# First attention of a transformer kernel on 8 cores: four banks for maxima, three single banks for scores, another order of the steps

## The chip, the cores and the metric

The kernel runs on the 8 cores of one Trainium2 chip, four to a die. The time is device microseconds of the slowest core. A profile shows one execution, on the slowest of its cores (core 5 here), with TensorE (PE, and PEld for its weight loads), VectorE (DVE), ScalarE (ACT), GpSimd (POOL) and SyncE (SP, whose queue issues the DMAs).

## The reference

Two transformer layers on one sequence of 2048 rows of 256, each sublayer wrapped as `x = x + layernorm(f(layernorm(x)))`. The change lies in the first sublayer, causal attention with 16 heads of 16:

```python
qkv = jnp.einsum('bsd,od->bso', x, w_project)        # x: (1, 2048, 256)
q, k, v = ...                                        # 16 heads of 16
att = jnp.einsum('bhqd,bhkd->bhqk', q, k) / math.sqrt(HEAD_DIM)
att = jnp.where(causal, -1e9, att)
att = jax.nn.softmax(att, axis=-1)
out = jnp.einsum('bhqk,bhkd->bhqd', att, v)
return jnp.einsum('bsd,od->bso', out, w_out)
```

Behind it follow a gated feed-forward layer, a second attention (16 heads of 128) and a mixture of 64 experts with top 8. All 8 cores compute the first two sublayers whole; the second attention and the experts are done for two blocks of 128 rows per core.

## The kernel before

The first attention is three blocks, each ended by a barrier of all engines. `first_projections` norms x, projects it to q, k and v, and stores q and k to DRAM, each number split in a high and a low part (`split_qk`). `narrow_attention` does the attention, `output_rows` the output projection.

`narrow_attention` takes the heads in 8 pairs p. For a pair, slot p % 2 of `keys` and `queries` holds both heads, one on the partitions from 0 and one on those from 64: 48 rows of high and low parts, and for the scores two more rows, which hold the negated row maximum in two parts. So a score matmul gives score minus maximum, and Exp can follow without a bias. Twelve DMAs of 128 KB (`Operands.load`) fill a slot.

A unit k is a pair and a quarter qi of 512 query rows; 32 units. The steps of a unit are:

- X, a maximum: one matmul of 128 queries with up to 512 keys in one PSUM bank of the ring `n_M`, on the diagonal with two small matmuls that add the mask; VectorE reduces the bank to one column. 8 (qi + 1) per unit, 640 in all.
- R: TensorE transposes the unit's 8 columns of negated maxima, ScalarE takes the high part, VectorE the low one, and SP moves both with four DMAs of 2 KB (`queries<-n_rows`) under the queries. The first score of the unit waits for these rows.
- H and S, scores of 128 keys with the unit's queries: H for the head on the partitions from 64, S for the other. An X and an H or S that follow each other use different rows of the array and run side by side. ScalarE takes Exp of both in one instruction (L1247), POOL clears what lies above the diagonal.
- PV: four matmuls that add two key blocks of both heads to the output bank `n_O`. 160 in all. "Step" below is one double step: four scores (two key blocks, two heads), with PV of the double step that stands two before it.
- W, after a unit's last PV: ScalarE copies the output bank, TensorE adds and turns it with four matmuls into a bank of the ring `n_M`, and VectorE writes the rows divided by their sum over V, which the pair no longer needs.

All five engines walk the same list, `NarrowSteps.steps`, each in order, so that a wait of one instruction holds all that stands behind it on its engine. PSUM has 8 banks: 3 for the ring of X, R and W (RING), 4 for scores (two halves of two banks, H and S of one key block side by side), 1 for the output. Maxima run ahead of the scores: until[k] of them are due LEAD steps before unit k begins; before that they come at up to 6 a step while less than 4 s + 52 are done, and then 4 a step.

SP loads the operands of pairs 0 and 1 within `first_projections`, ahead of the last stores of q and k; those of a later pair all at once when the pair before it starts.

## Time and profile before

| | us |
|---|---|
| median of 3 runs (1339.16 to 1399.49) | 1350.69 |
| the profiled execution | 1346.11 |
| its span on core 5, the slowest | 1344.4 |
| spans of the 8 cores | 1329.8 to 1344.4 |
| VectorE begins with maxima on core 5 | 91.0 |
| last bank of the first attention written to V on core 5 | 602.5 |
| PE / DVE / ACT / POOL busy, share of the span | 83 / 61 / 48 / 18% |

The first attention takes about 510 of the 1344 us. The mean granted clock of the cores lies between 0.915 and 0.928; where the share is 1.00 the array has 2.4 GHz, at 0.50 it has 1.2. Matmuls that overlap are counted once as busy, and the end of each is modelled, so starts are the safer thing to read: the time from one start to the next is what an instruction took of its engine. A row of the timeline merges neighbours of one kind (x4), and the brackets give the idle time before it and what ended that.

### The profile page before, as it was taken

What the parts mean: (1) busy time and instruction counts of PE and PEld (TensorE: products, weight loads), DVE (VectorE), ACT (ScalarE), POOL (GpSimd) and SP (SyncE); (2) the same over time, 40 slices, a digit from 0 to 9 for tenths busy, and PEclk for the clock granted to TensorE, in tenths of its full rate; (3) what the DMA queues carried; (4) which work ended last, traced back from release to release, by engine and by line L of the source; (5) the groups of instructions that cost most, each with busy time, mean ns of one, the idle gap of its engine ahead of it and who ended that gap; (6) DMA issues with size and microseconds to landing.
All of it is one profiled execution on the core that took longest, in us unless ns stands there. A gap on an engine that the chain in (4) does not pass through costs nothing. (4 is left out here: it accounts for less than half of the span.)

```text
span 1344.4 us, 21240 instructions; the slowest of 8 cores (1329.8 to 1344.4 us)
## 1 busy us (share of the span) xinstructions
PE 1114.6 (83%) x7584; PEld 797.8 (59%) x7584; DVE 820.2 (61%) x1825; ACT 650.8 (48%) x1062; POOL 246.4 (18%) x279
## 2 busy tenths in 40 slices
PE   2926989999999999984699993589999999984886
PEld 2823434344444444434588873478888888874775
DVE  4335687778788787816555557455555555543786
ACT  3401465566666666674522236234435444344444
POOL 2010010101011110102100003242221321201664
PEclk9955698799999999997699996789999999996999
DMA  3891003033030312003110100210111101004840
GB/s 94 201 121 24 1 2 49 9 41 45 6 48 2 49 22 29 2 1 86 24 25 16 25 0 1 55 32 1 32 32 33 32 1 32 17 1 145 228 148 9
DMA packets 38419, 57.93 MB, mean 43 GB/s; under 512 B 9963, under 2 KB 30253, under 8 KB 35885
## 3 DMA queue, kind: packets, MB, share of 16 engines
q1 hardware_dynamic: 38317, 56.57, 19.9%
q8 instruction: 64, 1.05, 0.3%
q14 instruction: 38, 0.31, 0.1%
HBM read 47.57 MB, written 8.72 MB: 42 GB/s over the span
## 5 line engine op out<-in xcount | busy, mean ns | idle before, releaser
L1277 DVE TENSOR_REDUCE n_pieces<-n_M 128x1 f32<-128x512 f32 (+3 forms) x640 | 348.0, 602 | 66.1 <-PE n_M L1166 59.0
L1166 PE MATMUL n_M<-keys,queries 48*128 48x512 f32 (+2 forms) x640 | 246.3, 465 | 59.3 <-DVE n_pieces L1277 26.8
L1191 PE MATMUL n_S<-queries,keys 50*128 50x512 f32 (+2 forms) x640 | 235.2, 452 | 13.7 <-DMA queries<-n_rows 11.5
L1166 PEld LDWEIGHTS n_M<-keys,queries 48*128 48x128 f32 x640 | 117.4, 200 | 202.8 <-DVE n_pieces L1277 142.8
L1247 ACT ACTIVATE N<-n_S 128x1024 f32<-128x1024 f32 (+3 forms) x160 | 141.2, 898 | 76.3 <-PE n_S L1191 74.3
L1247 ACT ACTIVATE X<-n_S 128x1024 f32<-128x1024 f32 (+3 forms) x160 | 140.4, 900 | 77.9 <-PE n_S L1191 76.0
L1191 PEld LDWEIGHTS n_S<-queries,keys 50*128 50x128 f32 x640 | 108.2, 193 | 26.5 <-DMA queries<-n_rows 12.3
L1561 PE MATMUL w_O<-w_rowsH,w_ptH 128*128 128x256 f32 x320 | 96.2, 301 | 3.6 <-DVE w_ptL L1744 2.8
L1637 ACT CAST w_ptH<-w_TR 128x512 fp32r<-128x512 f32 x80 | 46.8, 585 | 103.9 <-PE w_TR L1544 103.9
L1561 PE MATMUL w_O<-w_rowsH,w_ptL 128*128 128x256 f32 x320 | 90.2, 282 | 0.0
L1491 PE MATMUL w_S<-xH,w_reach 128*128 128x512 f32 x256 | 89.0, 399 | 1.4 <-DVE w_reach L1696 1.4
L1561 PE MATMUL w_O<-w_rowsL,w_ptH 128*128 128x256 f32 x320 | 90.1, 282 | 0.0
L1214 PE MATMUL n_O<-X,Y 128*32 128x512 f32 (+3 forms) x640 | 83.0, 569 | 0.0
L1214 PE MATMUL n_O<-N,Y 128*32 128x512 f32 (+3 forms) x640 | 81.2, 561 | 0.0
L1143 POOL TENSOR_SCALAR_AFFINE_SELECT N<-N 128x256 f32<-128x256 f32 x64 | 25.9, 406 | 294.7 <-ACT N L1247 294.7
L1864 POOL TENSOR_TENSOR e_wL<-e_wS,e_wH 128x768 fp32r<-128x768 f32 x33 | 63.3, 1936 | 74.2 <-ACT e_wH L1934 74.2
L1744 DVE TENSOR_TENSOR w_ptL<-w_TR,w_ptH 128x512 fp32r<-128x512 f32 x80 | 55.3, 692 | 31.1 <-ACT w_ptH L1637 30.6
L546 ACT ACTIVATE sg_f<-AB_f 128x512 f32<-128x512 f32 x32 | 19.1, 598 | 100.0 <-PE AB_f L494 100.0
L1561 PEld LDWEIGHTS w_O<-w_rowsH,w_ptH 128*128 128x128 f32 x320 | 60.9, 190 | 7.3 <-DVE w_ptL L1744 7.3
L1173 PE MATMUL n_M<-identB,n_late 64*128 64x64 bf16 x512 | 61.6, 204 | 0.0
L637 DVE TENSOR_TENSOR mid_f<-sg_f,AB_f 128x512 f32<-128x512 f32 x32 | 22.0, 688 | 64.1 <-ACT sg_f L546 63.8
L1561 PEld LDWEIGHTS w_O<-w_rowsL,w_ptH 128*128 128x128 f32 x320 | 61.1, 191 | 0.0
(283 smaller groups left out, 2578.1 us busy)
## 6 DMA issues: line engine op xcount, KB each, us to landing
split_qk<-f_stage SPq DMA_DIRECT2D x32, 256.0 KB, 5.9
e_wS<-in_expert_weights SPq DMA_DIRECT2D x4, 1920.0 KB, 23.8
keys<-split_qk SPq DMA_DIRECT2D x48, 128.0 KB, 6.7
queries<-split_qk SPq DMA_DIRECT2D x48, 128.0 KB, 7.7
X<-in_L_attn_x SPq DMA_DIRECT2D x8, 512.0 KB, 8.0
e_wS<-in_expert_weights SPq DMA_DIRECT2D x2, 1536.0 KB, 13.8
e_gate<-gates SPq DMA_DIRECT2D x4, 704.0 KB, 21.6
queries<-n_rows SPq DMA_DIRECT2D x128, 2.0 KB
```

The costliest lines, as they stand in the source:

```text
L1143: pool.affine_select(out=square, in_=square, compare_op=ALU.is_ge, fill=0.0, base=0, pattern=[[0, 2], [1, P]], channel_multiplier=-1).then ...
L1166: m = pe.matmul(out[:, 0:max(width, 2 * P)], ops.side(queries, h)[:, p % 2, i * P:(i + 1) * P], ops.side(keys, h)[:, p % 2, c * TQ:c * TQ ...
L1173: m = pe.matmul(out[:, at:at + P // 2], late[mine, (h + a) % 2, :], sh.identB[mine, mine], start=False, stop=(a == 1), skip_group_check=True)
L1191: m = pe.matmul(S[:, n % 2, h, at:TQ], ops.side(keys, h, 2)[:, p % 2, j * P:(j + 1) * P], ops.side(queries, h, 2)[:, p % 2, qi * TQ + at:( ...
L1214: m = pe.matmul(O[r:r + 32, at:TQ], vp[:, p % 2, j, h, :], probs[plan.at["S", ("S", k, j)] % len(probs)][:, h, at:TQ], start=(jj == 0 and ...
L1247: act.activation(probs[n % len(probs)][:, :, at:TQ], S[:, n % 2, :, at:TQ], ACT.Exp)\
L1277: dve.tensor_reduce(pieces[:, k % 2, h, i % BQ, c:c + 1], src[:, 0:width], AX.X, ALU.max)\
L1491: m = pe.matmul(out, x, y, start=(n == 0), stop=(n == len(passes) - 1))
L1561: m = pe.matmul(out, x, y, start=(j in (0, LONG, LONG + 1) and k == 0 and i == 0), stop=(j >= LONG - 1 and k == QUAD - 1 and i == 2))
L1637: act.copy(ptH[:, n % PRING, :], src).then_inc(s_high, 1)
L1744: dve.tensor_tensor(ptL[:, n % PRING, :], src, ptH[:, n % PRING, :], ALU.subtract)\
L1864: pool.tensor_tensor(wL[:, e % SLOTS, :], wS[:, e, :], wH[:, e % SLOTS, :], ALU.subtract)\
```

## The change

The ring of X, R and W gets four banks. Scores get a ring of three single banks: each score has its own bank, its own signal and its own Exp, 640 in place of 320. ScalarE, not VectorE, takes W's bank (to `raw` in SBUF); two steps later, at a new step N, VectorE takes the reciprocal of the sums and POOL multiplies and writes V.

The order of the steps is made by other rules. Maxima are due in even numbers by `goal`: for each unit until[k], less 8 (first pair) or 4.2 (later) per step that is left until LEAD = 4 steps before the unit; 44 stand ahead of the first score, for 24 before, and the last one stands in step 154, for step 147 before. R comes four maxima after the unit's last one. The last pair takes its quarters in reverse, the longest first.

The first block loads only pair 0 (12 DMAs). Pair 1 is loaded at the head of the next block, and each later pair three DMAs at a time at the first four PV of the pair before it. Elsewhere, signals that nobody waited for and an unused store are gone.

What it does to the order of three engines' instructions: first TensorE at the start of the attention, before. `n_M` is the ring of maxima, `n_late` the mask, `n_negmax` the maxima (the row that has it is R of unit 0), `n_S` the scores.

```order
L1166 MATMUL n_M<-keys,queries 128x512
L1173 MATMUL n_M<-identB,n_late 128x64 x2
L1180 MATMUL n_M<-ident,n_negmax 8x128
L1191 MATMUL n_S<-queries,keys 128x512 x2
L1191 MATMUL n_S<-queries,keys 128x384 x2
```

And now, first around R of unit 0, then around the first scores:

```order
L1180 MATMUL n_M<-keys,queries 128x256
L1187 MATMUL n_M<-identB,n_late 128x64 x2
L1194 MATMUL n_M<-ident,n_negmax 8x128
L1180 MATMUL n_M<-keys,queries 128x512 x2
...
L1180 MATMUL n_M<-keys,queries 128x384
L1187 MATMUL n_M<-identB,n_late 128x64 x2
L1180 MATMUL n_M<-keys,queries 128x512 x2
L1205 MATMUL n_S<-queries,keys 128x512 x2
L1205 MATMUL n_S<-queries,keys 128x384 x2
```

R stood behind 24 maxima and directly ahead of the first score. Now it stands behind 12, and 32 more follow before the score.

TensorE at the start of the last pair's first unit now (unit 28, qi = 3; its R is the second row, its first score the sixth):

```order
L1180 MATMUL n_M<-keys,queries 128x512
L1194 MATMUL n_M<-ident,n_negmax 8x128
L1205 MATMUL n_S<-queries,keys 128x256
L1226 MATMUL n_O<-X,Y 32x512 x4
L1180 MATMUL n_M<-keys,queries 128x256
L1187 MATMUL n_M<-identB,n_late 128x64 x2
L1205 MATMUL n_S<-queries,keys 128x512
```

Between R and the score that needs its rows stand one score, one PV and one maximum. The same holds for units 29 and 30. Before, R stood at least three PV ahead of its unit's first score from unit 2 on. In the fourth unit of the pairs before the last two PV, three H and four S now stand between.

ScalarE around the end of a unit, before (`Y<-n_O` is the copy of the output bank) and now:

```order
L1247 ACTIVATE X<-n_S 128x1024 x4
L1254 COPY Y<-n_O 128x512
L1247 ACTIVATE N<-n_S 128x1024 x2
L1239 CAST n_rows<-n_M 8x128
```

```order
L1260 ACTIVATE X<-n_S 128x512 x8
L1274 COPY Y<-n_O 128x512
L1260 ACTIVATE N<-n_S 128x512 x4
L1267 COPY n_raw<-n_M 128x136
```

Each Exp has become two of half the width, and the copy of W's bank is new.

```diff
@@ -760,18 +745,17 @@
         return t[h * self.SIDE:h * self.SIDE + self.ROWS + extra]
-    def load(self, sp, p):
+    def load(self, eng, p, pieces):
         slot, done = p % 2, self.s_ops[p % 2]
-        for h in range(2):
+        for n in pieces:
+            h, which, r = n // 6, 1 - n // 3 % 2, n % 3
+            part = ((0, 0, 1), (0, 1, 0))[which][r]
             mine = slice((2 * p + h) * self.HD, (2 * p + h + 1) * self.HD)
-            for r, part in enumerate((0, 1, 0)):
-                at = h * self.SIDE + r * self.HD
-                sp.dma_start(self.keys[at:at + self.HD, slot, :].bitcast(F32),
-                             self.split[part, 1, mine, :]).then_inc(done, 16)
-            for r, part in enumerate((0, 0, 1)):
-                at = h * self.SIDE + r * self.HD
-                sp.dma_start(self.queries[at:at + self.HD, slot, :].bitcast(F32),
-                             self.split[part, 0, mine, :]).then_inc(done, 16)
+            at = h * self.SIDE + r * self.HD
+            into = (self.queries, self.keys)[which]
+            eng.dma_start(into[at:at + self.HD, slot, :].bitcast(F32), self.split[part, which, mine, :])\
+                .then_inc(done, 16)
     def stored(self, eng, e):
@@ -818,8 +802,7 @@
...
                             sp.wait_ge(s_clear, 2)
-                            ops.load(sp, 0)
-                            ops.load(sp, 1)
+                            ops.load(sp, 0, range(ops.PIECES))
             @block.gpsimd
@@ -988,51 +971,68 @@
     LAG = 2
-    LEAD = 5
+    LEAD = 4
+    PER_PAIR = NQ * (NQ + 1)
     def __init__(self):
-        self.units = [(p, qi) for p in range(PAIRS) for qi in range(NQ)]
+        self.units = [(p, qi) for p in range(PAIRS) for qi in (range(NQ) if p < PAIRS - 1 else reversed(range(NQ)))]
         double = [(k, jj) for k, (_, qi) in enumerate(self.units) for jj in range(2 * (qi + 1))]
+        first = [double.index((k, 0)) for k in range(len(self.units))]
         maxima, until = [], []
...
             until.append(len(maxima))
-        first = [n for n, (k, jj) in enumerate(double) if jj == 0]
+        def goal(s):
+            return min(len(maxima), max(2 * math.ceil((until[k] - max(0, at - self.LEAD - s) * (8 if k < NQ else 4.2)) / 2)
+                                        for k, at in enumerate(first)))
         steps, late = [], {}
-        done, turned, before = 0, 0, 0
-        for s in range(len(double) + self.LAG + 2):
-            near = [until[k] for k, at in enumerate(first) if at <= s + self.LEAD]
-            goal = min(len(maxima), max(near[-1], min(4 * s + 52, done + 6)))
-            new, settled, before, done = maxima[done:goal], before, done, goal
-            if s < len(double):
-                k, jj = double[s]
-                while turned < len(self.units) and (until[turned] <= settled or turned == k):
-                    if until[turned] > before:
-                        steps += new
-                        new = []
+        done, turned = 0, 0
+        def some(n):
+            nonlocal done, turned
+            for x in maxima[done:done + n]:
+                steps.append(x)
+                done += 1
+                if turned < len(until) and done >= min(until[turned] + 4, len(maxima)):
                     steps.append(("R", turned))
                     turned += 1
-                for j in (2 * jj, 2 * jj + 1):
-                    steps += new[:1] + [("H", k, j)] + new[1:2] + [("S", k, j)]
-                    new = new[2:]
+        some(goal(0))
+        for s in range(len(double) + self.LAG + 2):
+            due = goal(s)
+            if s < len(double):
+                for j in (2 * double[s][1], 2 * double[s][1] + 1):
+                    for kind in ("H", "S"):
+                        some(min(1, due - done))
+                        while kind == "H" and turned <= double[s][0]:
+                            steps.append(("R", turned))
+                            turned += 1
+                        steps.append((kind, double[s][0], j))
             if 0 <= s - self.LAG < len(double):
...
                     late[s + 1] = k
-            steps += new
+            some(due - done)
+            if s - 1 in late:
+                steps.append(("N", late.pop(s - 1)))
             if s in late:
-                steps.append(("W", late.pop(s)))
-        steps += [("W", k) for k in late.values()]
+                steps.append(("W", late[s]))
+        for k in late.values():
+            steps += [x for x in (("W", k), ("N", k)) if x not in steps]
         self.steps, self.at, self.count = steps, {}, {}
...
             kinds = [s[0]] + ["ring"] * (s[0] in "XRW")
+            kinds += ["exp"] * (s[0] in "HS") + ["freed"] * (s[0] in "XR")
             kinds += ["diagonal"] * (s[0] == "S" and s[2] // BQ == self.units[s[1]][1])
...
                 self.count[kind] = self.at[kind, s] + 1
+        self.ring = [s for s in steps if s[0] in "XRW"]
         self.last = {}
@@ -1049,7 +1049,7 @@
...
     keys, queries = ops.keys, ops.queries
-    RING = 3
+    RING, SRING = 4, 3
     VC = HD + 1
@@ -1062,24 +1062,25 @@
...
         rows = sb("rows", [2 * BQ, 2, 2, P], F32R)
-        inv = sb("inv", [P, BQ, 2], F32)
+        raw = sb("raw", [P, 2, BQ, 2, VC], F32)
+        inv = sb("inv", [P, 2, BQ, 2, 1], F32)
         collapse = sb("collapse", [P, 2 * VC], F32)
...
         M = ctx.enter_context(nc.psum_tensor("n_M", [P, RING, TQ], F32))
-        S = ctx.enter_context(nc.psum_tensor("n_S", [P, 2, 2, TQ], F32))
@@ -1098,16 +1099,19 @@
                                          rows[h * BQ:(h + 1) * BQ, k % 2, x, :].bitcast(F32)).then_inc(s_row[k % 2], 16)
+                ops.load(sp, 1, range(ops.PIECES))
                 for e in range(NQ * 4 - ops.STAGES, NQ * 4):
...
                         max_rows(step[1])
-                    elif step[0] == "PV" and step[2] == 0 and step[1] % NQ == 0 and 2 <= step[1] // NQ + 1 < PAIRS:
-                        p = step[1] // NQ + 1
-                        scored(sp, NQ * (p - 1) - 1)
-                        ops.load(sp, p)
+                    elif step[0] == "PV":
+                        p, n = step[1] // NQ + 1, plan.at["PV", step] % plan.PER_PAIR
+                        if 2 <= p < PAIRS and n < 4:
+                            if n == 0:
+                                scored(sp, NQ * (p - 1) - 1)
+                            ops.load(sp, p, range(3 * n, 3 * n + 3))
             @block.gpsimd
@@ -1137,20 +1141,30 @@
...
                         n, at = plan.at["S", step], offset(k, j)
-                        pool.wait_ge(s_exp, n + 1)
+                        pool.wait_ge(s_exp, plan.at["exp", step] + 1)
                         square = probs[n % len(probs)][:, :, at:at + P]
...
                         values(step[1] // NQ + 1)
+                    elif step[0] == "N":
+                        k = step[1]
+                        p, qi = plan.units[k]
+                        pool.wait_ge(s_inv, k + 1)
+                        pool.wait_ge(s_vp, p + 1)
+                        pool.tensor_tensor(V[:, qi * BQ:(qi + 1) * BQ, p * PART:(p + 1) * PART].rearrange(
+                            "p b (h c) -> p b h c", h=2), raw[:, k % 2, :, :, 0:HD],
+                            inv[:, k % 2].broadcast_to([P, BQ, 2, HD]), ALU.mult).then_inc(s_rows, 1)
             @block.tensor
...
                     e = plan.at["ring", step]
-                    if e >= RING:
-                        pe.wait_ge(s_free, e - RING + 1)
+                    if e >= RING and plan.ring[e - RING][0] == "W":
+                        pe.wait_ge(s_raw, plan.ring[e - RING][1] + 1)
+                    elif e >= RING:
+                        pe.wait_ge(s_free, plan.at["freed", plan.ring[e - RING]] + 1)
                     return M[:, e % RING, :]
@@ -1181,18 +1195,16 @@
...
                         p, qi = plan.units[k]
-                        n, at = plan.at[kind, step], min(offset(k, j), TQ - 2 * P)
+                        n, at = plan.at["exp", step], min(offset(k, j), TQ - 2 * P)
                         h = 1 if kind == "H" else 0
...
                             pe.wait_ge(s_row[k % 2], 64 * (k // 2 + 1))
-                        if h and n >= 2:
-                            pe.wait_ge(s_exp, n - 1)
-                        m = pe.matmul(S[:, n % 2, h, at:TQ], ops.side(keys, h, 2)[:, p % 2, j * P:(j + 1) * P],
-                                      ops.side(queries, h, 2)[:, p % 2, qi * TQ + at:(qi + 1) * TQ],
-                                      start=True, stop=True)
-                        if not h:
-                            m.then_inc(s_scores, 1)
+                        if n >= SRING:
+                            pe.wait_ge(s_exp, n - SRING + 1)
+                        pe.matmul(S[:, n % SRING, at:TQ], ops.side(keys, h, 2)[:, p % 2, j * P:(j + 1) * P],
+                                  ops.side(queries, h, 2)[:, p % 2, qi * TQ + at:(qi + 1) * TQ],
+                                  start=True, stop=True).then_inc(s_scores, 1)
                     elif kind == "PV":
@@ -1237,15 +1249,23 @@
...
                         act.copy(rows[:, k % 2, 0, :], src[0:2 * BQ, 0:P]).then_inc(s_high, 1)
-                    elif kind == "S":
+                    elif kind in ("H", "S"):
                         _, k, j = step
-                        n, at = plan.at["S", step], offset(k, j)
-                        act.wait_ge(s_scores, n + 1)
-                        if n >= len(probs):
+                        n, at = plan.at[kind, step], offset(k, j)
+                        e, h = plan.at["exp", step], 1 if kind == "H" else 0
+                        act.wait_ge(s_scores, e + 1)
+                        if h and n >= len(probs):
                             act.wait_ge(s_pv, (n - len(probs)) // 2 + 1)
-                        act.activation(probs[n % len(probs)][:, :, at:TQ], S[:, n % 2, :, at:TQ], ACT.Exp)\
+                        act.activation(probs[n % len(probs)][:, h, at:TQ], S[:, e % SRING, at:TQ], ACT.Exp)\
                             .then_inc(s_exp, 1)
+                    elif kind == "W":
+                        k, e = step[1], plan.at["ring", step]
+                        act.wait_ge(s_ring, e + 1)
+                        if k >= 2:
+                            act.wait_ge(s_rows, k - 1)
+                        act.copy(raw[:, k % 2], M[:, e % RING, 0:BQ * 2 * VC].rearrange(
+                            "p (b h c) -> p b h c", b=BQ, h=2)).then_inc(s_raw, 1)
                     elif kind == "PV" and step == plan.last["PV", step[1]]:
@@ -1289,19 +1309,12 @@
...
                             .then_inc(s_free, 1)
-                    elif kind == "W":
+                    elif kind == "N":
                         k = step[1]
-                        p, qi = plan.units[k]
-                        sums = src[:, 0:BQ * 2 * VC].rearrange("p (b h c) -> p b h c", b=BQ, h=2)
-                        dve.wait_ge(s_vp, p + 1)
-                        if k:
-                            dve.wait_ge(s_free, plan.at["ring", ("W", k - 1)] + 1)
-                        dve.reciprocal(inv[:], sums[:, :, :, HD]).then_inc(s_inv, 1)
-                        dve.wait_ge(s_inv, k + 1)
-                        dve.tensor_tensor(V[:, qi * BQ:(qi + 1) * BQ, p * PART:(p + 1) * PART].rearrange(
-                            "p b (h c) -> p b h c", h=2), sums[:, :, :, 0:HD],
-                            inv[:].unsqueeze(3).broadcast_to([P, BQ, 2, HD]), ALU.mult).then_inc(s_free, 1)
+                        dve.wait_ge(s_raw, k + 1)
+                        if k >= 2:
+                            dve.wait_ge(s_rows, k - 1)
+                        dve.reciprocal(inv[:, k % 2], raw[:, k % 2, :, :, HD:VC]).then_inc(s_inv, 1)
...
```

## Rows read from the trace of the kernel before

**Rows 1.** Windows (us, PE, PEld, DVE, ACT, POOL busy, clock, DMA) and part 2 of the page.
```profile
240.00:250.00 10.00, 10.00 (x50) 4.88 (x48) 5.09 (x12) 3.92 (x5) 0.00 (x0) 0.50 0.00 1
300.00:570.00 270.00, 247.49 (x1951) 116.27 (x1951) 218.15 (x447) 176.69 (x224) 33.11 (x80) 1.00 0.18 25
...
DMA  3891003033030312003110100210111101004840
GB/s 94 201 121 24 1 2 49 9 41 45 6 48 2 49 22 29 2 1 86 24 25 16 25 0 1 55 32 1 32 32 33 32 1 32 17 1 145 228 148 9
```

**Rows 2.** Timeline of POOL: start, us, what.
```profile
440.24 0.61 POOL L1118 COPY Y<-V 128x512 f32<-128x512 f32 x1
498.25 0.61 POOL L1118 COPY Y<-V 128x512 f32<-128x512 f32 x1
```

**Rows 3.** Timeline of one double step, all engines.
```profile
411.98 0.50 PE L1166 MATMUL n_M<-keys,queries 48*128 48x512 f32 x1
...
412.51 2.22 DVE L1277 TENSOR_REDUCE n_pieces<-n_M 128x1 f32<-128x512 f32 x4 [0.71 <-PE n_M L1166]
...
413.26 0.44 PE L1166 MATMUL n_M<-keys,queries 48*128 48x384 f32 x1 [0.29 <-DVE n_pieces L1277]
...
413.71 1.06 PE L1214 MATMUL n_O<-N,Y 128*32 128x512 f32 x8
...
414.70 0.49 PE L1166 MATMUL n_M<-keys,queries 48*128 48x512 f32 x1
```

**Rows 4.** Groups by form from 300 to 570 us: busy, mean ns | idle before.
```profile
L1277 DVE TENSOR_REDUCE n_pieces<-n_M 128x1 f32<-128x512 f32 x265 | 166.4, 682 | 22.1 <-PE n_M L1166 21.4
...
L1247 ACT ACTIVATE X<-n_S 128x1024 f32<-128x1024 f32 x64 | 64.8, 1028 | 23.2 <-PE n_S L1191 22.5
...
L1247 ACT ACTIVATE X<-n_S 128x512 f32<-128x512 f32 x10 | 6.0, 598 | 10.5 <-PE n_S L1191 10.5
```

**Rows 5.** Waits of DVE from 300 to 570 us: total, times, longest.
```profile
DVE n_inv L1300 <- PE n_M L1223: 20.2, 19, 1.6
```

**Rows 6.** Timeline of the start of the attention.
```profile
73.50 1.25 SPq L769 DMA_DIRECT2D keys<-split_qk  x3
...
84.46 1.83 SPq L814 DMA_DIRECT2D split_qk<-f_stage  x4
...
90.28 0.59 PE L1166 MATMUL n_M<-keys,queries 48*128 48x256 f32 x2 [24.23 <-DVE n_late L1262]
...
103.20 0.37 PE L1180 MATMUL n_M<-ident,n_negmax 128*8 128x128 f32 x1
...
107.59 2.64 SPq L1097 DMA_DIRECT2D queries<-n_rows  x4
111.28 1.11 PE L1191 MATMUL n_S<-queries,keys 50*128 50x512 f32 x4 [7.70 <-DMA queries<-n_rows]
...
134.02 1.93 PE L1214 MATMUL n_O<-X,Y 128*32 128x512 f32 x8
```

**Rows 7.** Timeline of the end of the attention.
```profile
573.10 0.63 PE L1214 MATMUL n_O<-X,Y 128*32 128x256 f32 x8
573.66 0.50 PE L1191 MATMUL n_S<-queries,keys 50*128 50x512 f32 x2
...
576.75 0.28 PE L1180 MATMUL n_M<-ident,n_negmax 128*8 128x128 f32 x1
576.96 0.73 PE L1191 MATMUL n_S<-queries,keys 50*128 50x512 f32 x4
...
577.76 2.42 SPq L1097 DMA_DIRECT2D queries<-n_rows  x4
...
588.31 1.08 PE L1223 MATMUL n_M<-n_collapse,Y 128*128 128x34 f32 x8
...
597.73 1.07 PE L1214 MATMUL n_O<-X,Y 128*32 128x512 f32 x8
...
602.22 0.29 DVE L1302 TENSOR_TENSOR V<-n_M,n_inv 128x128 f32<-128x128 f32 x1
```

49 lines of the change are left out of this document (18 added, 31 removed).

## The prediction

> **What bounds it now.** I read the windows first, then what repeats, then one step of it, then the two ends.
>
> From 300 to 570 us the TensorE matmuls are busy 247.5 of 270 us, VectorE 218.2, ScalarE 176.7, with the granted clock at 1.00, its 2.4 GHz level [rows 1]. No engine is full, and the sum repeats with the pair of heads: the copy of V for the next pair starts at 440.24 and again at 498.25, so a pair takes 58.0 us [rows 2], and it is 20 double steps: 2.90 us each.
>
> One double step shows why [rows 3]. At 411.98 the first maximum and the first score start side by side on different rows of the array. VectorE starts to reduce that maximum at 412.51, 0.53 later; one reduction of 512 columns takes 0.682 [rows 4]; at 413.26, 1.28 after the start, the fourth maximum starts, and its row names VectorE as what it waited for: the ring for maxima has three banks. The weighted values (PV) follow 0.45 later at 413.71 and the next step 0.99 after that. So this step is 1.28 + 0.45 + 0.99 = 2.72 us. The four reductions are in 2.22 us, so VectorE is not full; TensorE waits for one bank.
>
> Per pair: 16 PV of 0.99 and 4 narrow ones (573.10 to 573.66, 0.56) [rows 7] are 18.1; 4 W of about 1.0 (1.08 with the modelled end) and 4 R of 0.21 (576.75 to 576.96) [rows 7] are 4.8; clearing the output bank some 0.3. What is left of 58.0 is 34.8, or 1.74 for each of the 20 phases of scores and maxima.
>
> **The change, part by part.**
>
> *Rings.* Maxima get four banks. The fourth maximum then needs the reduction before the previous step's end, which is done: this wait goes. Scores get three single banks in place of two double ones, and the fourth score of a step needs the Exp of the first. What is late next is therefore that: score start to its evacuation 0.53 (as for VectorE, 411.98 to 412.51 [rows 3]), one Exp of 512 columns 0.598 [rows 4], and 0.07 from its end to the matmul (413.26 less 412.51 + 0.68 [rows 3]): 1.20 after the start. To PV it stays 0.43. A full phase becomes 1.63. In the second diagonal step of a unit, 4 of 20, the first Exp has 256 columns, and the phase goes by issue, about 1.3 (my estimate: 0.34 and twice 0.24 between scores, and 0.43 to PV). Sum: 16 x 1.63 + 4 x 1.3 = 31.3 for 34.8. Against it, a pair has a few maxima outside the phases (0.5, my estimate: two pairs of them). With PV, W, R and the clearing as before (18.1, 4.8, 0.3) a pair takes 55.0 for 58.0. VectorE's share of a pair is 218.2 / 270 x 58 = 46.9 [rows 1], so it does not set the pace.
>
> *ScalarE.* 320 Exp become 640. Four of 0.598 are 2.39 per full step for two of 1.028, 2.06 [rows 4]; with O copy, cast and the new copy of W it stays below the 1.63 + 0.99 = 2.62 of a step and its share of W, so I cost it at nothing; its cover is a quarter microsecond a step, and if that is gone rival 2 holds. The Trainium skill (ScalarE: Activation LUTs, What ACT_TABLE_LOAD costs) has 186 ns + 0.833 ns per column for an Exp with immediate operands, and an overlap of 93 ns back to back. By it the split costs 320 x 93 ns = 30 us of ScalarE (an estimate), and if that engine set the pace the time would be higher by as much; the trace agrees with its slope and start, 0.598 for 512 columns and 1.028 for 1024, and doesn't show the overlap in these rows.
>
> *W and N.* VectorE sat 20.2 us in 19 waits for W between 300 and 570 [rows 5], 1.06 each. ScalarE now copies W's bank, VectorE takes the reciprocal two steps later and POOL multiplies. It takes 1.06 + 0.29 (the multiply at 602.22 [rows 7]) off VectorE per unit, but TensorE does not wait for VectorE any more, so on the path it is worth 0 to 1 us per unit; I take 0, because the scores' wait stands behind it. POOL is busy a tenth of the time and is read by nobody before the block's end: 0 there, 0.7 at the end.
>
> *The start.* SP issued 24 operand loads from 73.50 and only then the last stores, 84.46 [rows 6]; behind them came the barrier, and when POOL and VectorE had made the masks, the first maxima at 90.28. A load takes SP (84.46 - 73.50) / 24 = 0.46 us. With 12 of them moved behind the barrier 5.5 us go from that; but the first pair's own loads have to land. The slice from 67 to 101 us moved 121 GB/s with the DMA engines 9 tenths busy [rows 1]; 12 loads of 128 KB at that rate are 13.0 us: 86.5. I take that as the start of the maxima, 3.8 earlier. Then 44 maxima stand ahead of the first score in place of 24. 24 took 12.9 (90.28 to 103.20); 20 more at 0.57 and two R are 12.5: first score at 112, where it was 111.28. But R0 is now emitted after 12 maxima, and its rows travel under the other 32, where before the engine stood 7.7 us for them [rows 6]; and the 26 maxima that stood in one block in the second step are gone. Both kernels have 52 maxima behind them at the first PV: it was at 134.02, and is now 112 + three steps at the 1.2 GHz level with few maxima, 5.5: 117.5. Gain 16.5. Bounds: 10 (the row transfer arrives behind the second pair's loads, whose 13 us now start at about 93, and holds the first score to 116 or so, and again at the second unit) to 20.
>
> *R and its rows.* A unit's first score needs four small transfers. From R (576.75) to SP's first issue (577.76) is 1.01 with ScalarE hardly loaded, four issues 2.42 (577.76) [rows 7], and from the last issue's end (107.59 + 2.64) to the score at 111.28 1.05 [rows 6]: 4.5 us; behind a running Exp and a running reduction up to 5.8. I take 5.3. Before, R of a pair's fourth unit stood three steps ahead. Now it stands 1.28 + 0.99 + 1.3 + 0.99 = 4.6 ahead: 0.7 of waiting in each of six pairs (0 to 1.2). In the last pair, in reverse order, R of units 28, 29 and 30 has one score, one PV and one maximum behind it, 1.75: 3.5 each, 10.6 in all (8 to 12), with TensorE, ScalarE and VectorE idle.
>
> *The end.* Before, the last 13 steps had no maxima and ran at (597.73 - 573.66) / 13 = 1.85 [rows 7], since the two double banks let the scores run on. From 498.25 (the copy waits for the last PV of the pair before, that of step 121 [rows 2]) to 597.73 were 99.5 us for 38 steps. Now maxima reach to step 154, and a step without them still waits for the Exp of its first score. 38 steps: 30 x 1.63 + 8 x 1.3 = 59.3, PV 34.2, 8 W 8.0, 6 R 1.3, the rest 1.0: 103.8; the waits for rows 10.6; POOL's end 0.7. That is 115.1 for 99.5: a loss of 15.6.
>
> **Sum** against the profiled execution, 1346.1 us: start -16.5; first pair 0 (at the lower clock TensorE's own work sets it); five pairs at 55.0 + 0.7 = 55.7 for 58.0, -11.5; last stretch +15.6; the SP signals taken out of the later stages, which nothing waits for, 0. That is -12.4: **1334 us**. The median of the runs shown is 1350.7, 4.6 above the profiled one; I forecast against the profiled one, since 1399 pulls the spread up.
>
> **Rivals.**
>
> 1. *The score ring does not hold.* If the fourth score is seldom late, because ScalarE's first Exp is there earlier or the maxima ahead of it took the time anyway, a phase is what issue needs, 0.34 + 0.24 + 0.24 + 0.43 = 1.25 with masks 1.35. Then a pair is 27 + 18.1 + 4.8 + 0.8 = 50.7 to 52, 6 to 7 less than 58, and VectorE's 46.9, less 1.2 for W, still fits. Start -16.5, five pairs -32, last stretch +5: 1303. For it: no engine is full [rows 1]. Against it: the wait for a bank at 413.26 is of this very kind. 20%.
>
> 2. *Slower: ScalarE falls behind.* An Exp that waits for its own score gets no overlap with the one before; after a unit's end the O copy (512 columns, like an Exp), W copy and cast come on top of 2.39 in a step of 2.63, so the first Exp of the next step starts 0.5 late and the fourth score with it, and a late Exp delays the next. It decides when ScalarE has over 0.24 of other work per step. Price: 0.5 in each of 32 units, 16, and 0.1 in each of 160 steps, 16: 1334 + 32 = 1366. With the waits for rows at their upper end (+5) and the start at its lower gain (+6.5) it is 1377. For it: the margin is a tenth of a step. Against it: ScalarE's other work is 1.1 us per five steps. 17%, of which a third beyond 2%.
>
> 3. *The clock.* 240 to 250 us ran at 0.50, the 1.2 GHz level, with TensorE busy 10.00 of 10 and 12 VectorE instructions, where the stretch from 300 has 16.6 in 10 us [rows 1]: 10 us there lose 2.8. The cores ended between 1329.8 and 1344.4, in the order of their mean clocks for the most part. Three stops of 3.5 us near the end, after which the engine may run at the lower level for 20 to 40 us: +6 to +11, 1343. Or TensorE, which stands less, is let down less often, and the slowest core ends like the fastest, 13 less: 1321. 18% for the two together.
>
> 4. *The change does only part of what it says:* the start gains nothing, because the first rows wait for the second pair's loads: 1334 + 10 = 1344. 10%.
>
> The forecast itself gets 35%, with its own range of 1322 to 1346.
>
> **Range and chances.** 2% (27 us) is about what a measurement of this kernel tells from no change. Cutting off the lower half of rival 1 and the upper third of rival 2: 1304 to 1363. Faster by over 2%: most of rival 1, and the low side of 3 and of the forecast, 0.26. Slower by over 2%: 0.08. Within: 0.66.
>
> **What would show it.** In the profile of the changed kernel: the fourth score row of a step 1.20 after the first, naming the Exp as what ended its wait; the maxima's matmuls hardly waiting for VectorE; copies of V 56 us apart; first PV near 117; waits of scores for the rows of the maxima of 3 to 4 us three times after 540 and under 1 us once per pair; no step without maxima under 2.4 us. It is wrong if copies of V are 53 or less, or 58 or more, apart, or the attention ends (602.22 now) outside 580 to 605.

## The result: 5% slower, where no change was the likeliest

| | before | after |
|---|---|---|
| median, us | 1346.76 | 1425.43 (1414.76 to 1466.25, 4 runs) |
| ratio, 95% interval | | 1.051 (1.039 to 1.062) |
| the profiled execution's span, slowest core | 1344.4 | 1416.1 |
| spans of the 8 cores | 1329.8 to 1344.4 | 1373.3 to 1416.1 |
| mean granted clock of the cores | 0.915 to 0.928 | 0.839 to 0.880 |
| first PV, mean of the cores | 130.1 | 116.0 |
| pair of heads at the 2.4 GHz level | 58.0 | 57.1 |
| time from the copy of V for pair 2 to that for pair 7, mean | 293.9 | 315.1 |
| from there to the last write of V ("last stretch"), mean | 104.0 | 151.9 |
| the attention's end, range | 587.6 to 602.2 | 629.6 to 668.5 |

Executions of one kernel come in a fast and a slow kind, in the slow one the cores of a die show a lower mean clock, and as two of the four behind 1425.43 are slow, every ratio and every median from here on is of fast executions alone: 1414.8 for the changed kernel (three, 1403.6 to 1417.9).

The forecast was 1334 us with a range of 1304 to 1363: wrong, in size and in sign. After has its slowest core in core 0, before in core 5. Between these two cores the span grows by 71.7 us, and four pieces make it: -7.7 up to the copy of V for pair 2 (193.06 for 200.77), +17.9 in the five pairs that follow (315.4 for 297.5), +54.2 in the last stretch (158.2 for 104.0) and +7.3 behind the attention.

The start of the maxima and of PV in the changed kernel, TensorE on core 0, to be held against [rows 6] (start, us, what, idle time before it in brackets):

```profile
86.38 0.59 PE L1180 MATMUL n_M<-keys,queries 48*128 48x256 f32 x2 [17.70 <-DMA queries<-split_qk]
...
91.50 0.37 PE L1194 MATMUL n_M<-ident,n_negmax 128*8 128x128 f32 x1 [0.22 <-DVE n_pieces L1297]
...
108.59 1.53 PE L1205 MATMUL n_S<-queries,keys 50*128 50x512 f32 x3
...
116.68 1.93 PE L1226 MATMUL n_O<-X,Y 128*32 128x512 f32 x8
```

The maxima begin at 86.38 (forecast 86.5), R of unit 0 stands at 91.50 with maxima behind it, and no score waits for its rows. The first PV is at 116.68, where 117.5 was forecast.

The copies of V on POOL of the same core, to be held against [rows 2]:

```profile
321.62 0.61 POOL L1122 COPY Y<-V 128x512 f32<-128x512 f32 x1
378.83 0.61 POOL L1122 COPY Y<-V 128x512 f32<-128x512 f32 x1
443.02 0.62 POOL L1122 COPY Y<-V 128x512 f32<-128x512 f32 x1
508.49 0.61 POOL L1122 COPY Y<-V 128x512 f32<-128x512 f32 x1
```

One pair takes 57.21, the next two 64.19 and 65.47, though their instructions are the same. The windows show why (window, its length, then busy time and count of PE, PEld, DVE, ACT and POOL, the granted clock, DMA share, GB/s):

```profile
321.62:378.83 57.21, 55.83 (x423) 27.18 (x423) 44.96 (x93) 40.55 (x93) 8.71 (x22) 1.00 0.22 30
378.83:443.02 64.19, 63.02 (x423) 31.50 (x423) 45.20 (x93) 40.87 (x93) 8.70 (x22) 0.84 0.19 26
...
508.49:666.70 158.21, 144.01 (x739) 66.21 (x737) 63.31 (x129) 79.44 (x175) 15.24 (x38) 0.64 0.08 11
...
380.00:400.00 20.00, 20.00 (x99) 11.03 (x100) 9.75 (x21) 9.11 (x22) 2.44 (x6) 0.51 0.58 80
...
570.00:618.00 48.00, 45.42 (x206) 20.69 (x206) 19.86 (x39) 23.54 (x48) 2.04 (x5) 0.50 0.00 1
```

Both pairs have 423 matmuls, and VectorE and ScalarE are busy the same 45 and 41 us. Only the granted clock differs: 20 us at 0.51 right behind the copy at 378.83, with TensorE busy every moment, then 1.00 again. In the last stretch it is 0.50 over 48 us on end. That TensorE is the busiest engine in the profile's page (86%) says little by itself: part of it is the same work at half the clock.

Read in slices of 2 us for each core, the clock is at 1.2 GHz for 81 us (mean of the cores) of the 315 between the copies for pairs 2 and 7, and for 93 of the last stretch's 152. Before it was 10 and 0. In 22 of 40 pairs (five pairs on each of the 8 cores) the clock fell, each time 0.1 to 1.6 us behind the copy of V: two steps into a new pair.

In this one execution cores 0 to 3 show a third level besides, 0.81, for 67 to 131 us each: on cores 0 and 1 ahead of 229 us, on 2 and 3 behind 1214. It isn't counted as 1.2 GHz here, and no other profile has it. Cores 4 to 7 are free of it and show the same: 316.1 us for the five pairs, 149.5 for the last stretch, and 1395.2 for the slowest of them, against 1344.4 before.

A fall looks like this on core 6, TensorE; the copy of V is at 421.54:

```profile
420.23 0.27 PE L1194 MATMUL n_M<-ident,n_negmax 128*8 128x128 f32 x1 [0.45 <-DVE n_pieces L1297]
420.43 0.38 PE L1205 MATMUL n_S<-queries,keys 50*128 50x256 f32 x1
420.74 0.63 PE L1226 MATMUL n_O<-N,Y 128*32 128x256 f32 x8
...
423.85 1.93 PE L1226 MATMUL n_O<-X,Y 128*32 128x512 f32 x8
425.70 1.92 PE L1235 MATMUL n_M<-n_collapse,Y 128*128 128x34 f32 x8
```

Eight PV matmuls of 512 columns take 1.93 at 423.85, for 1.06 in [rows 3]. Of the 22 falls 15 last 17 to 24 us and make their pair 6 to 9 us longer, six last 44 or 61 and make it 16 to 23 longer, and one lasts 3.

The last pair has its three stops for rows. TensorE at the first one on core 6, and the sum of such waits on core 0 between 490 and 650 us (total, times, longest):

```profile
542.15 0.90 PE L1205 MATMUL n_S<-queries,keys 50*128 50x512 f32 x2 [3.49 <-DMA queries<-n_rows]
...
544.35 1.93 PE L1226 MATMUL n_O<-N,Y 128*32 128x512 f32 x8
...
PE n_S L1205 <- DMA queries<-n_rows: 5.8, 3, 3.5
```

The stop is 3.49 us, as forecast. On all 8 cores the clock falls 1 to 3.5 us after the beginning of this first stop, and stays at 1.2 GHz until the attention is over, but for 3 to 27 us in between. On five of the cores the last pair has, ahead of that, a fall at its copy of V too, as on core 0 at 508.7 us.

### The profile page after: what moved, and what is told of

It is laid out like the page before. It is cut to its first block and busy times, and to the rows that moved or that the text cites. A ratio compares the mean times of both kernels' runs of the same rounds, so it can differ in the third digit from the quotient of the medians.

```text
span 1416.1 us, 21643 instructions; the slowest of 8 cores (1373.3 to 1416.1 us)
## 1 busy us (share of the span) xinstructions
PE 1219.8 (86%) x7584; PEld 863.5 (61%) x7584; DVE 812.9 (57%) x1793; ACT 676.9 (48%) x1414; POOL 259.9 (18%) x311
## 5 line engine op out<-in xcount | busy, mean ns | idle before, releaser
L1205 PE MATMUL n_S<-queries,keys 50*128 50x512 f32 (+2 forms) x640 | 266.3, 520 | 12.4 <-DMA queries<-n_rows 5.8
L1180 PE MATMUL n_M<-keys,queries 48*128 48x512 f32 (+2 forms) x640 | 232.9, 486 | 20.4 <-DMA queries<-split_qk 17.7
L1180 PEld LDWEIGHTS n_M<-keys,queries 48*128 48x128 f32 x640 | 129.3, 232 | 154.4 <-DVE n_pieces L1297 100.2
L1260 ACT ACTIVATE X<-n_S 128x512 f32<-128x512 f32 (+3 forms) x320 | 150.6, 541 | 77.5 <-PE n_S L1205 73.6
L1260 ACT ACTIVATE N<-n_S 128x512 f32<-128x512 f32 (+3 forms) x320 | 148.5, 541 | 70.7 <-PE n_S L1205 69.4
L1205 PEld LDWEIGHTS n_S<-queries,keys 50*128 50x128 f32 x640 | 128.6, 226 | 60.1 <-ACT N L1260 20.7
L1226 PE MATMUL n_O<-N,Y 128*32 128x512 f32 (+3 forms) x640 | 101.2, 686 | 0.0
L1226 PE MATMUL n_O<-X,Y 128*32 128x512 f32 (+3 forms) x640 | 99.7, 671 | 0.0
L1757 DVE TENSOR_TENSOR w_ptL<-w_TR,w_ptH 128x512 fp32r<-128x512 f32 x80 | 55.3, 691 | 31.9 <-ACT w_ptH L1650 31.2
L1235 PEld LDWEIGHTS n_M<-n_collapse,Y 128*128 128x128 f32 x256 | 43.7, 258 | 40.1 <-issue 21.6
L1156 POOL TENSOR_TENSOR V<-n_raw,n_inv 128x128 f32<-128x128 f32 x32 | 12.9, 404 | 271.7 <-DVE n_inv L1317 271.7
```

The source lines that it names most:

```text
L1180: m = pe.matmul(out[:, 0:max(width, 2 * P)], ops.side(queries, h)[:, p % 2, i * P:(i + 1) * P], ops.side(keys, h)[:, p % 2, c * TQ:c * TQ ...
L1205: pe.matmul(S[:, n % SRING, at:TQ], ops.side(keys, h, 2)[:, p % 2, j * P:(j + 1) * P], ops.side(queries, h, 2)[:, p % 2, qi * TQ + at:(qi ...
L1226: m = pe.matmul(O[r:r + 32, at:TQ], vp[:, p % 2, j, h, :], probs[plan.at["S", ("S", k, j)] % len(probs)][:, h, at:TQ], start=(jj == 0 and ...
L1235: m = pe.matmul(out[:, b * 2 * VC:(b + 1) * 2 * VC], oc[:, k % 2, b * P:(b + 1) * P], collapse[:], start=True, stop=True)
L1260: act.activation(probs[n % len(probs)][:, h, at:TQ], S[:, e % SRING, at:TQ], ACT.Exp)\
L1757: dve.tensor_tensor(ptL[:, n % PRING, :], src, ptH[:, n % PRING, :], ALU.subtract)\
```

## The experiments

"Pair" is the shortest distance of two copies of V; "low" is the time at 1.2 GHz between the copies for pairs 2 and 7 and in the last stretch; the other columns behind the ratio are means of the 8 cores of the profiled execution. The median is in us; e2, e4 and e9 have no ratio, and their medians rest on one, two and two executions.

| kernel | median | ratio to before | first PV | pair | low | last stretch |
|---|---|---|---|---|---|---|
| before | 1346.6 | | 130.1 | 58.0 | 10, 0 | 104.0 |
| after | 1414.8 | 1.051 (1.039 to 1.062) | 116.0 | 57.1 | 81, 93 | 151.9 |
| e1_old_order | 1345.6 | 0.998 (0.994 to 1.002) | 125.3 | 55.3 | 0, 39 | 122.8 |
| e2_new_order | 1403.7 | | 121.3 | 58.5 | 58, 65 | 138.9 |
| e3_start_loads | 1347.0 | 0.998 (0.995 to 1.002) | 127.7 | 58.0 | 3, 0 | 104.0 |
| e4_forward | 1403.0 | | 116.8 | 57.1 | 82, 93 | 146.1 |
| e5_need_old_r | 1347.9 | 1.002 (0.998 to 1.005) | 122.9 | 56.8 | 20, 18 | 117.9 |
| e6_old_pace_new_r | 1350.5 | 1.002 (0.998 to 1.005) | 121.8 | 56.3 | 0, 54 | 131.1 |
| e7_full_width | 1369.3 | 1.018 (1.013 to 1.024) | 117.5 | 58.3 | 0, 56 | 142.2 |
| e8_repeat_scores | 1325.5 | 0.987 (0.980 to 0.993) | 124.4 | 55.3 | 0, 0 | 108.6 |
| e9_best | 1317.5 | | 119.4 | 55.3 | 0, 4 | 110.0 |
| e10_after_repeat | 1408.3 | 1.045 (1.039 to 1.052) | 116.5 | 57.0 | 84, 98 | 154.4 |
| e11_best_again | 1319.5 | 0.978 (0.972 to 0.983) | 119.6 | 55.3 | 0, 11 | 112.7 |
| e12_more_at_starts | 1380.6 | 1.023 (1.019 to 1.027) | 116.1 | 57.2 | 3, 69 | 144.2 |

The theory to begin with was that the order of the steps costs the time through the clock; the rivals were the banks with their single Exp, the loads, and the reversed last pair.

### Banks and order apart: e1, e2, e3

e1_old_order is the changed kernel with the order of the one before (banks, single Exp, W by ScalarE, N and the loads as changed):

```diff
-    LEAD = 4
+    LEAD = 5
...
-        self.units = [(p, qi) for p in range(PAIRS) for qi in (range(NQ) if p < PAIRS - 1 else reversed(range(NQ)))]
+        self.units = [(p, qi) for p in range(PAIRS) for qi in range(NQ)]
...
-            due = goal(s)
+            near = [until[k] for k, at in enumerate(first) if at <= s + self.LEAD]
+            goal = min(len(maxima), max(near[-1], min(4 * s + 52, done + 6)))
```

> The changed kernel's banks, single Exp, W copy by ScalarE, N and loads, but the steps in the order of the kernel before (LEAD 5, up to 6 maxima a step and then 4, quarters forward). Theory A (the new order lets TensorE's clock fall: maxima by need leave parts without them, and R too close to its unit): few falls in the attention, share of the granted clock near 0.92, time 1330 to 1350. Theory B (the single score banks and the halved Exp make the engine's work uneven and let the clock fall, whatever the order): falls stay, 1390 to 1430.

e2_new_order is the kernel before with `NarrowSteps` of the changed one (its old banks and double Exp kept), e3_start_loads the kernel before with one line moved:

```diff
                             ops.load(sp, 0)
-                            ops.load(sp, 1)
...
+                ops.load(sp, 1)
```

> The kernel before with its three banks for maxima, two double banks for scores and VectorE's W, but with the new order of steps (the loads as before). Theory A: falls at the starts of pairs and after the last pair's waits for rows, 1390 to 1430. Theory B: 1340 to 1365, the last pair's waits (3 x 3.5 us) alone against it.

> The kernel before with one thing changed: the second pair's 12 operand loads are issued at the head of the attention block and not ahead of the last stores of the block before. Both theories: the attention begins 4 to 5.5 us earlier, and with the start's stop for rows shorter the time is 1337 to 1345; no change of the clock.

The order alone (e2) makes the old kernel about as slow as the changed one, with a pair at 2.4 GHz of 58.5 us for 58.0; the banks without it (e1) take a pair from 58.0 to 55.3 us on all 8 cores, and none of their 40 pairs has a fall. So the order is what costs. The falls of e2 stand in other places, though: of 21, twelve begin 5.5 to 6.6 us ahead of the copy of V, five 1 us and four 12 us behind it. The loads' place (e3) changes nothing that can be measured.

But e1 is no faster in all. Its last stretch is 19 us longer than before: it has a clock at 1.2 GHz over its last dozen steps, which hold no maxima. The kernel before ran them in 1.85 each, at 2.4 GHz [rows 7]. In the mean of the cores its attention still ends 9 us earlier, but two cores reach the copy of V for pair 2 only at 196 us, against 179 to 184 on the others, and the slowest of all ends it 2 us earlier.

### The last pair and the two rules of the order: e4, e5, e6

e4_forward is the changed kernel with the last pair in forward order; there R does not stand right ahead of its scores. e5_need_old_r is e4 with R placed by the old rule, e6_old_pace_new_r is e1 with R placed by the new one. The part of e5 that places R:

```diff
-                if turned < len(until) and done >= min(until[turned] + 4, len(maxima)):
-                    steps.append(("R", turned))
-                    turned += 1
...
+            while s < len(double) and turned < len(until) and (until[turned] <= settled or turned == double[s][0]):
+                steps.append(("R", turned))
+                turned += 1
```

> The changed kernel with the last pair's quarters in forward order, so that no R stands right ahead of its unit's first score. Theory A in its narrow form (the three stops of 3.5 us in the last pair are what puts the clock down, and it stays down for the 60 to 90 us that follow): the last 38 steps return to about 105 us and the time falls by 25 to 40, to 1385 to 1400. If the clock falls there without the stops as well (no maxima, so less work on the array), it falls by the 10 us of the stops alone, to 1415.

> The changed kernel with maxima by need, the last pair forward, but R by the rule of before: at the head of a step, once the unit's maxima were all issued by the end of the step before last. Theory P (the pace is what lets the clock fall: which maxima run beside which scores, 6 in one step and 2 in another of each pair): falls at the starts of pairs as in the changed kernel, pairs of 64 to 75 us among those of 57, time as e4's 1403 or a little over (R of unit 0 stands right ahead of the first score again). Theory R (R inside a phase of scores, behind its unit's last maximum by four, is what does it): no falls between 200 and 500 us, pairs of 55.3, 1345 to 1360.

> The mirror of e5: e1 (new banks, old pace, forward) with R by the new rule, four maxima behind the unit's last, wherever that falls within a step. Theory P: no falls between 200 and 500 us, pairs near 55.3, about 1345. Theory R: falls and pairs of 64 to 75 us, 1390 to 1410.

Forward order takes the stops away and brings 12 us by the medians, and 5 by the mean end of the attention, about what the stops themselves cost. Falls in 25 of 40 pairs and 93 low us at the end stay: the stops are not needed for a low clock there. Of the two rules, the pace by need with the old R has 7 falls in 40 pairs, three of them only 3 us long, and the new R with the old pace has none; so neither of the two theories held. Both together give 22 to 25. At 2.4 GHz a pair takes 55.3 us with neither, 56.3 with the new R, 56.8 with the pace, 57.1 with both.

### Does more work in the array hold the clock? e7, e8, e10, e12

e7_full_width is the changed kernel with every maximum and score matmul 512 columns wide, where on the diagonal they had 256 or 384; the extra columns are not read.

```diff
-                        m = pe.matmul(out[:, 0:max(width, 2 * P)], ops.side(queries, h)[:, p % 2, i * P:(i + 1) * P],
-                                      ops.side(keys, h)[:, p % 2, c * TQ:c * TQ + max(width, 2 * P)], start=True,
+                        m = pe.matmul(out[:, 0:TQ], ops.side(queries, h)[:, p % 2, i * P:(i + 1) * P],
+                                      ops.side(keys, h)[:, p % 2, c * TQ:(c + 1) * TQ], start=True,
...
-                        n, at = plan.at["exp", step], min(offset(k, j), TQ - 2 * P)
+                        n, at = plan.at["exp", step], 0
```

> The changed kernel with every matmul of maxima and scores over all 512 columns, on the diagonal too, where 128 to 384 of them are read: more work on the array in the narrow steps at the same order and waits (about 0.1 us more for a narrow score, 2 to 3 us a pair). If the clock falls because the array has too little to do in the narrow steps with which each pair begins and ends, the falls get rare and the time drops below 1400 in spite of the work added. If they come from the waits or from the order alone, it rises to 1430 to 1450.

e8_repeat_scores is e1 with a score repeated into its own bank, in the 12 last steps and one at the start whose third score has no maximum ahead of it:

```diff
+                        quiet = h and j % 2 and plan.steps[now - 1][0] != "X"
+                        for _ in range(2 if quiet else 0):
+                            pe.matmul(S[:, n % SRING, at:TQ], ops.side(keys, h, 2)[:, p % 2, j * P:(j + 1) * P],
+                                      ops.side(queries, h, 2)[:, p % 2, qi * TQ + at:(qi + 1) * TQ],
+                                      start=True, stop=True)
```

> e1 (new banks, old order) with the third score of each step that has no maxima issued three times into the same bank (same result), while TensorE would wait for the first Exp anyway. e1's pairs took 55.3 us and its copy of V for the last pair stood 28 us ahead of the kernel before, and the lower clock from 540 on took all of it back. If the clock falls there because the array has little to do without maxima, it stays up now: 1318 to 1330. If it falls for another reason, 1345 to 1355.

e7 has 58.3 us a pair and no fall in any of them: more work for TensorE, and 45 us less in all than the changed kernel. e8 is faster than both kernels. The steps without maxima at the end, TensorE of core 0, first of e1 and then of e8:

```profile
553.52 1.93 PE L1215 MATMUL n_O<-X,Y 128*32 128x512 f32 x8
555.38 1.22 PE L1194 MATMUL n_S<-queries,keys 50*128 50x512 f32 x3
556.86 0.79 PE L1194 MATMUL n_S<-queries,keys 50*128 50x512 f32 x1 [0.26 <-ACT X L1249]
557.58 1.94 PE L1215 MATMUL n_O<-N,Y 128*32 128x512 f32 x8
```

```profile
542.32 1.07 PE L1220 MATMUL n_O<-X,Y 128*32 128x512 f32 x8
543.32 0.51 PE L1199 MATMUL n_S<-queries,keys 50*128 50x512 f32 x2
543.65 0.62 PE L1196 MATMUL n_S<-queries,keys 50*128 50x512 f32 x2
544.11 0.88 PE L1199 MATMUL n_S<-queries,keys 50*128 50x512 f32 x2
544.92 1.06 PE L1220 MATMUL n_O<-N,Y 128*32 128x512 f32 x8
```

From PV to PV it is 4.06 us in e1, and 2.60 in e8 with two matmuls more (L1196). The windows of this end, e1 and e8:

```profile
550.00:570.00 20.00, 18.59 (x67) 6.28 (x70) 0.20 (x1) 9.46 (x21) 2.03 (x5) 0.50 0.00 0
```

```profile
540.00:560.00 20.00, 19.86 (x117) 8.24 (x117) 0.20 (x1) 15.14 (x33) 2.03 (x5) 1.00 0.00 1
```

VectorE idles in both; the clock is 0.50 in one and 1.00 in the other.

e10_after_repeat puts the same edit into the changed kernel, and e12_more_at_starts makes it there in other steps: the first two units of pairs 1 to 6, the second of pair 0, and the last two steps of pairs 0 to 6:

```diff
-                        quiet = h and j % 2 and plan.steps[now - 1][0] != "X"
+                        quiet = h and j % 2 and 0 < k < 4 * PAIRS - 4 and (k % 4 < 2 or k % 4 == 3 and j >= 12)
```

> The changed kernel, with one edit: the third score of each step without maxima is issued three times instead of once. Maxima run to step 154 there, so this adds work only in the steps that the pace leaves without any. The three stops for rows in the last pair stay, and the order of the steps stays. Theory (the clock falls at the pairs' starts by the order of steps there, and the last stretch is held low by the stops, with full work behind them or not): falls at the starts of pairs remain, the last stretch from the copy of V for pair 7 to the last write of V stays 135 to 150 us for 142 to 158, and the time is 1410 to 1425. Rival (the last stretch is held low by too little array work between the stops): its clock is up again a few us behind each stop, it takes 115 to 125 us, and the time is 1385 to 1400.

> The changed kernel, with one edit: in the steps around the start of each pair but the first and last (the last two of the fourth unit and those of the first and second unit, 8 of 20) the third score is issued three times. Order, waits and the last pair stay as in the changed kernel. Theory (the clock falls at a pair's start because the array gets too little from this order there; more array work holds it up, as narrow maxima at full width did in e7): falls at the starts of pairs go or become few, a pair takes 57.1 plus at most 3, the last stretch stays 142 to 158, and the time is 1375 to 1395. Rival (it is another property of this place, such as the switch between kinds of matmul or the stop for R, and the wider maxima of e7 helped by what they did elsewhere): falls stay as many as before, and the time is 1425 to 1445.

e10 repeats a score in 18 steps only, 11 of them in the last pair, and changes nothing (1.045 for 1.051): its clock is 0.50 with TensorE busy 53.04 of 56 us. e12 takes nearly all falls away, 3 us low for 81, at 57.2 us a pair for 57.1: the repeats cost nothing that can be seen. Its median is 34 below that of the changed kernel, and its attention ends 33 us earlier in the mean, 27.9 of that in the five pairs; its last stretch is still 144.2. There the three stops remain, and on all 8 cores of e10 and of e12 the clock falls 0.8 to 3.8 us after the first of them begins. The same 20 us behind the copy of V, in e12 on core 0 (to be read against 380:400 above), and then its last stretch:

```profile
229.00:249.00 20.00, 19.56 (x152) 10.78 (x144) 15.81 (x33) 13.08 (x32) 4.23 (x10) 1.00 0.59 80
556.00:600.00 44.00, 38.36 (x164) 14.56 (x156) 4.80 (x13) 16.98 (x41) 5.67 (x14) 0.50 0.00 1
```

In e10, core 4:

```profile
604.00:660.00 56.00, 53.04 (x232) 25.09 (x232) 11.02 (x25) 24.94 (x55) 5.67 (x14) 0.50 0.00 1
```

### A version that beats both: e9, e11

e8 with the new start, which is 44 maxima ahead of the first score, R of unit 0 behind 12 and of unit 1 behind 28 of them; then the old pace. Both labels are the same kernel.

```diff
-        done, turned, before = 0, 0, 0
+        done, turned, before = 44, 2, 44
+        steps += maxima[:12] + [("R", 0)] + maxima[12:28] + [("R", 1)] + maxima[28:44]
```

> The order of the kernel before with the new banks, the third score of each step without maxima issued three times (as in the fastest run so far, 1328.7 us), and one thing more of the new start: 44 maxima ahead of the first score, with R of unit 0 behind 12 of them and R of unit 1 behind 28, so that the first rows travel under the maxima. Theory (TensorE's clock decides, and the start is worth what its own terms said): the rows' wait of 7.7 us ahead of the first score goes, no falls of the clock come back since pace and R of the later pairs are as before, and the time is 1318 to 1324. Rival: the start is work that only moves (the loads of pair 1 still stand ahead of the barrier, and the steps of pair 0 are bound by TensorE at the lower clock), so the first PV comes less than 4 us earlier and the time stays 1325 to 1331.

> The kernel of e9_best again, whose two undisturbed executions took 1317.5 us: for an interval. Theory (the start's terms hold, the clock stays up as in e8): 0.977 to 0.984 of before. Rival (those two were lucky and the usual time is that of e8): 0.985 to 0.99.

As e9 it took 1317.5 us, and as e11 it has 0.978 (0.972 to 0.983), 1319.5 us by the median: 2% faster than before. The interval of e8 (0.980 to 0.993) overlaps it a little, so the start's part is likely but not settled. The first PV comes 5 us earlier than in e8 (119.6 for 124.4), and the copy for pair 2 by 7. The repeats don't hold the clock every time: the last stretch is 108.6 us on all 8 cores of e8, but 119 to 120 on one core of e9 and on three of e11, with 27 to 30 us at 1.2 GHz.

## Why the prediction was wrong, step by step

- **The start** was right: first PV 116.7 for 117.5, maxima at 86.4 for 86.5. Its 16.5 us are there at the first PV (17.3 between the two slowest cores) and, in the mean of the cores, at the copy of V for pair 2 (178.4 for 195.6). On core 0, with 48 us at 1.2 GHz from 140 on, 7.7 of them were left there.
- **Rings.** The mechanism and the size hold, at 2.4 GHz and for the old order. A step of the changed kernel on core 0 at 2.4 GHz, TensorE and ScalarE:

```profile
353.15 0.50 PE L1205 MATMUL n_S<-queries,keys 50*128 50x512 f32 x1
...
354.33 0.49 PE L1205 MATMUL n_S<-queries,keys 50*128 50x512 f32 x1
354.75 0.63 PE L1226 MATMUL n_O<-N,Y 128*32 128x256 f32 x8
...
355.33 0.50 PE L1205 MATMUL n_S<-queries,keys 50*128 50x512 f32 x1
...
356.78 0.50 PE L1205 MATMUL n_S<-queries,keys 50*128 50x512 f32 x1 [0.16 <-ACT N L1260]
357.21 1.07 PE L1226 MATMUL n_O<-X,Y 128*32 128x512 f32 x8
```

```profile
353.68 2.07 ACT L1260 ACTIVATE X<-n_S 128x512 f32<-128x512 f32 x4 [0.33 <-PE n_S L1205]
355.61 0.62 ACT L1274 COPY Y<-n_O 128x512 f32<-128x512 f32 x1
356.08 2.12 ACT L1260 ACTIVATE N<-n_S 128x512 f32<-128x512 f32 x4
```

  The group of these Exp from 321.62 to 378.83 us (busy, mean ns):

```profile
L1260 ACT ACTIVATE X<-n_S 128x512 f32<-128x512 f32 x28 | 14.9, 612 | 4.4 <-PE n_S L1205 4.2
```

  The fourth score stands 1.18 behind the first (forecast 1.20) and PV 1.60 (1.63). With the old order a pair is 55.3 for the 55.0 of the sum. What the sum lacked is what the new order costs at 2.4 GHz, 1.8 more: 57.1, for 55.7 with R's 0.7 in it. Part of it is R itself, which waits 0.45 for the reduction before it (420.23 above); the rest isn't resolved.
- **ScalarE**, counted at nothing: right for the most part. Four Exp take 2.07 on end, as much as two double ones took, 2.06. The Trainium skill (ScalarE: Activation LUTs, What ACT_TABLE_LOAD costs) has consecutive instructions overlap by 93 ns; this trace agrees in kind, as four of a mean of 0.612 in 2.07 overlap by 0.126 each. The one delay that rival 2 named is there: behind the O copy the Exp starts at 356.08, 0.75 after its score and not 0.53, and PV comes at 1.88 in place of 1.60, once a unit, 1.1 a pair. The 55.3 of e1 hold this delay too (0.62 to 0.75).
- **R and its rows.** In the pairs before the last 0.7 each was forecast, and it was 0: on core 0 the profile's page has 5.8 us of scores waiting for rows in the whole span, and the waits have the same 5.8 in the last pair alone. In the last pair three stops, the longest 3.49 for 3.5; together 5.7 to 8.6 us of waiting on the 8 cores where 10.6 were forecast, probably since at 1.2 GHz what stands between R and the score takes longer: the second and third stop, which the low clock precedes, are 1.1 to 2.6.
- **The five pairs and the end, without a term for the clock**: this is the step that failed. The five pairs were to take 278.5 and took 315.1 in the mean, of which 29.6 are above five times the 57.1 of a pair at 2.4 GHz. The last stretch was to be 115.1 and was 151.9 (142.5 to 158.2). So each is 37 us over. The terms that the end had (rows, maxima to step 154, the wait for the Exp) are in the trace; it had none for the clock. The nearest measure of such an end without a low clock is e8, 108.6 with the old order and no stops, where the sum had 104.5 without its waits for rows. The loss of 15.6 is also overstated by 2 to 4.5: 115.1 holds the last PV, the last W and POOL's end, and the 99.5 it is set against ends where the last PV begins; to the last write of V it was 104.0.
- **Rival 3, the clock**, was the right mechanism with 18% and the wrong size: 6 to 11 us for the falls behind the stops, where the two stretches together took 73 more than forecast. It took falls as something that stops cause. The first stop does have one behind it on every core, but e4 has no such stop and as many low us, and the 22 falls at the pairs' starts have none either. The sum rested on "the granted clock at 1.00" of [rows 1] as a property of the kernel, though the same group showed 240:250 at 0.50 with TensorE busy 10.00 of 10. That row was taken as a price to pay once, and not as a sign that the clock can fall in this work with no stop at all, and so in every pair. No case of the prediction had that, and the chance of slower, 0.08, came for the most part from rival 2.

- **The other rivals** fell: the score ring holds (rival 1 had 50.7 to 52 us a pair, and it was 55.3 or more), ScalarE is late only behind the O copy (rival 2), and the start brought its gain (rival 4).

What stays open: which property of the new order at a pair's start lets the clock fall. Most falls need both rules, and more columns (e7) or repeated matmuls (e12) there undo them, which speaks for the array's work and against a wait; but no run here tells what of the sequence counts. In the 3 us ahead of a copy of V, where the clock was at 1.00, the matmuls that begin have 4992 columns together in the changed kernel and in e4, 5504 in e12, 5760 in e7, 6528 in e5, 7168 in e6 and 7296 in e1 (each one on part of the array counted by itself). So the orders differ there, but that number doesn't decide alone: e7 has no fall, and e5, with more, has 7. Also open is why e10's repeats did not hold the last stretch when e8's did: its order, its stops and its starting clock differ at once. A last pair with R further ahead and no stops in reverse order was not tried.

## What to carry to other kernels

- Where a window shows the clock at 1.2 GHz with TensorE busy all the time, every change of the order needs a term for the clock, in both directions, and the first view of the changed kernel should be the clock per core and per slice, before any wait is read.
- Judge a change of buffers and one of the order apart. Here the first was worth 2.7 us a pair, and the second, alone, took the median from 1346.6 to 1403.7.
- In steps where TensorE waits for another engine anyway, a repeated matmul can be free, and may buy the clock: from e1 to e8 the last stretch went from 122.8 to 108.6 us and the median from 1345.6 to 1325.5, for 26 matmuls. In e10, with 36, it bought nothing.

## What the runs showed of the hardware

- The granted clock fell to 1.2 GHz and stayed there 17 to 61 us (21 of 22 falls of the changed kernel) with TensorE busy, on core 0 for 20.00 of 20 us, and with no idle time over 0.45 us in the 10 us before it. In e10 it stayed with 53.04 of 56 busy.
- At 1.2 GHz eight PV matmuls take 1.93 for 1.06, but a pair 63 to 80 for 57.1: 81 low us cost 29.6. That the low clock fills waits for other engines, and so costs less than half of its time, is likely and was not tested.
- More work in the array shortened the time three times: 1414.8 to 1369.3 by wider matmuls, 1414.8 to 1380.6 and 1345.6 to 1325.5 by repeated ones.
- At the first stop of 3.5 us in the last pair the clock fell 0.8 to 3.8 us after the stop began, on all 8 cores of the changed kernel, of e10 and of e12.
